# State 3 scaled by ScalarE, an input product one unit later, and z's silu ahead of xc's

## The chip, the core and the metric

The kernel runs on one core of one Trainium2 chip. The metric is device time of one execution in microseconds (us). Before the change it is 3057.08 us, the median of 3 runs (3055.82 to 3057.71).

## The reference

Two layers follow each other on x of 16 sequences x 512 positions x 256 features, all in float32. The first is a state-space (Mamba) block, with a layer norm before and after it and a residual; the second a mixture of low-rank experts. Only the first is touched. With L = 512, 512 inner channels and 16 states per channel:

```
xc, z = split(layernorm(x) @ W_in.T)              # 512 channels each
xc    = silu(causal_conv4(xc) + conv_b)
delta, B, C = split(xc @ W_x.T)                   # 64, 16, 16
delta = softplus(delta @ W_dt.T + b_dt)
h[l]  = exp(delta[l] * A) * h[l-1] + delta[l] * B[l] * xc[l]     # per channel and state
y     = sum over states of h * C  + Dp * xc
x     = x + layernorm((y * silu(z)) @ W_out.T)
```

The recurrence over l is computed as a scan.

## The kernel before

The program is unrolled: 16 sequences, one after the other, and then the experts. Within a sequence the 512 channels are 4 chunks of 128 partitions, so there are 16 x 4 = 64 units, each of them a pair of state n and chunk i. In unit 4n + i five engines do this:

- GpSimd writes `v` (u times B of state n, 4 instructions a state, line 383), for all chunks of the state at once and in time order on the partitions. `v` has two buffers, by n.
- TensorE flips `v` into `bx_ps` (channels on the partitions), and flips the finished `h` of an older unit back into one of two banks `ht_ps` (both line 808). The flip of `h` is five units behind the scan.
- ScalarE computes the decay `da` = exp(delta * A) for the unit four ahead (line 532).
- VectorE scans: `h` from `da` and `bx_ps` (line 715).
- The flipped `h` is multiplied by C and summed over the states. For the states that stand in `SHARED` ScalarE does the multiplication (line 550) into one of two buffers `part`, or for the second of them straight into `part_sum`; a DMA that GpSimd issues then adds the 1024 KB of `part` to `part_sum` (line 370). For the other states VectorE multiplies and accumulates into `y_acc` (line 701; the first of them, line 698). When a state's copy or accumulation is done, its `ht_ps` bank is free again.

Each engine runs its instructions in the order in which they are written. What belongs to the neighbouring sequences is hung on units by tables of numbers: at unit q of sequence m, `prep` does a piece of sequence m + 1 and `tail` a piece of sequence m - 1. The pieces that matter here:

- `X_IN`: at which unit TensorE starts the product of normed x with `w_in` for a chunk of xc (two matmuls in two units, line 803). One unit after its start ScalarE copies the product four times, scaled by the taps of the convolution: three into `tap` (line 450) and one into `xc` (line 452). Before it starts, the product for chunk 0 waits for the `y1` of the older sequence (VectorE, line 676).
- `CONV`: GpSimd adds the three taps of a chunk, one a unit, from unit 16 on (line 323).
- `SILU`, unit 28: ScalarE takes the silu of all xc of the next sequence and of all z of this one. The silu is in another table set than exp and ln, so there is a table load before and one after.
- `OUT`: the output product of the sequence before, on TensorE, in units 18 to 28.
- `SUM_AT`: after which step GpSimd issues the DMA of a piece (16 means: in the next sequence, after its step 0). It waits until ScalarE has written the piece and until the DMA before has landed. `LATER` leaves out the state that goes straight into `part_sum`.

The names and lines of the change: `SHARED` and `SUM_AT` at the top, `X_IN` in `mamba_phase`, and the `SILU` branch of `prep` in `scalar`.

Of the kernel before, what the change touches and what calls it, by code (L numbers as in the profile page):

```python
# [25 lines left out]
TT, MC, DC = T // P, DM // P, DI // P  # L26
# [2 lines left out]
ER, FC = E * R, FF // P  # L29
EPS = 1e-5  # L30

SHARED = ((0, 1, 6, 7, 9, 12, 14), (0, 1, 6, 7, 9, 12, 14), (0, 1, 6, 7, 9, 12, 14), (0, 1, 6, 7, 9, 12, 14))
TURNS = len(SHARED[0])
DIRECT = 1
LATER = tuple(k for k in range(TURNS) if k != DIRECT)
SUM_AT = (6, 9, 11, 12, 14, 16)
LAG = 1
YS, PS, SUMS = DC * (NS - TURNS), DC * TURNS, len(LATER)
LORA_SCALE = 2.0
# [2 lines left out]
def shared(n, i):  # L42

    return n in SHARED[i]


def on_act(n, i):

    return sum(shared(*divmod(t, DC)) for t in range(DC * n + i))
# [7 lines left out]
def turn_done(k):  # L57

    return max(on_act(SHARED[i][k], i) for i in range(DC)) + 1


def begun(count):

    return not isinstance(count, int) or count > 0
# [31 lines left out]
def mamba_phase(nc, ctx, x, w, x2_dram, consts):  # L96
# [133 lines left out]

    XN_FLIP = (1, 2)
    ACC_FLIP = (6, 7, 8, 9)
    X_IN, Z_IN = ((10, 13, 16, 20), (49, 52, 56, 58))
    OUT = (18, 19, 22, 23, 25, 26, 27, 28)
    DT_IN = (30, 31, 33, 35)
    DT = (36, 39, 42, 45)
# [30 lines left out]
    def x_bank(c):  # L267

        return c % 2 if c < 2 else 0
# [41 lines left out]
    def gpsimd(pool, ffn):  # L311
# [50 lines left out]
        def add_parts(m, n):  # L362

            for k, turn in enumerate(LATER):
                if SUM_AT[k] == n and (m < SEQS - 1 or k < SUMS - 1):
                    pool.wait_ge(part_ready, PS * m + turn_done(max(turn, DIRECT)))
# [51 lines left out]
    def scalar(act, ffn):  # L418
        early, split, run = ffn(act)

        def gate_silu(s, par):
            act.wait_ge(z_raw_ready, DC * (s + 1))
            nc.scalar.activation(zs[:, par], zs[:, par], ACT.Silu).then_inc(zs_ready, 1)
# [9 lines left out]
        def prep(s, par, q):  # L433
            if q in XN_COPY:
                k = XN_COPY.index(q)
                if begun(DC * s):
                    act.wait_ge(zin_done, DC * s)
                act.wait_ge(xn_tp, MC * s + k + 1)
                nc.scalar.activation(xn_t[:, k], side[:, k], ACT.Copy).then_inc(xn_t_ready, 1)
            for c in range(DC):  # L440
                if q == X_IN[c] + IN_COPY:

                    if begun(DC * (s - 2) + c + 1):
                        act.wait_ge(y1_done, DC * (s - 2) + c + 1)
                        act.wait_ge(u_ready, DC * (s - 1))
                    if begun(DC * s + c - 1):
                        act.wait_ge(conv_step, (TAPS - 1) * (DC * s + c - 1))
                    act.wait_ge(xin_done, DC * s + c + 1)
                    for k in range(TAPS - 1):
                        nc.scalar.activation(tap[:, c % 2, k], side[:, x_bank(c)], ACT.Copy, scale=conv_w[:, c, k:k + 1])\  # L450
                            .then_inc(tap_step, 1)
                    nc.scalar.activation(xc[:, par, c], side[:, x_bank(c)], ACT.Identity, bias=conv_b[:, c:c + 1],  # L452
                                         scale=conv_w[:, c, TAPS - 1:TAPS]).then_inc(tap_ready, 1)
                if q == Z_IN[c] + IN_COPY:

                    if begun(DC * (s - 2) + c + 1):
                        act.wait_ge(g_done, DC * (s - 2) + c + 1)
                    act.wait_ge(zin_done, DC * s + c + 1)
                    nc.scalar.activation(zs[:, par, c], side[:, 0], ACT.Copy).then_inc(z_raw_ready, 1)
            if q == SILU:  # L460
                act.wait_ge(conv_step, (TAPS - 1) * DC * (s + 1))
                nc.scalar.activation(xc[:, par], xc[:, par], ACT.Silu).then_inc(xc_ready, 1)
                if begun(s):
                    gate_silu(s - 1, 1 - par)
                nc.scalar.preload_act_table_set("natural_log_exp_and_others")
            if q == DT_COPY:
                if begun(DC * s):
                    act.wait_ge(dt_done, DC * s)
                    act.wait_ge(bc_done, s)
                act.wait_ge(dtr_done, s + 1)  # L470
                nc.scalar.activation(dt_raw[:, :], side[0:DTR + 2 * NS, 0], ACT.Copy).then_inc(dt_raw_ready, 1)
            if q == BC_COPY:
                if begun(UNITS * (s - 1)):
                    act.wait_ge(y_done, YS * (s - 1))
                    act.wait_ge(part_ready, PS * (s - 1))
                    act.wait_ge(v_ready, UNITS * (s - 1))
                act.wait_ge(bc_done, s + 1)
                nc.scalar.activation(bc[:, par].rearrange("p j n -> p (j n)"), side[:, 1, 0:TT * 2 * NS], ACT.Copy)\
                    .then_inc(bc_ready, 1)
            if q in SOFTPLUS:  # L480
                c = SOFTPLUS.index(q)
                if begun(2 * (s - 1)):
                    act.wait_ge(oproj_done, 2 * (s - 1))
                if begun(DC * (s - 1)):
                    act.wait_ge(g_done, DC * (s - 1))
                if begun(DC * s):
                    act.wait_ge(u_tp, DC * s)
                    act.wait_ge(u_ready, DC * s)
                act.wait_ge(dt_done, DC * s + c + 1)
                nc.scalar.activation(sp_abs[:, c], side[:, 0], ACT.Abs, bias=b_dt[:, c:c + 1]).then_inc(abs_ready, 1)  # L490
                nc.scalar.activation(sp_relu[:, c], side[:, 0], ACT.Relu, bias=b_dt[:, c:c + 1])\
                    .then_inc(relu_ready, 1)
                act.wait_ge(abs_ready, DC * s + c + 1)
                nc.scalar.activation(sp_abs[:, c], sp_abs[:, c], ACT.Exp, scale=-1.0).then_inc(exp_ready, 1)
                act.wait_ge(exp_ready, DC * s + c + 1)
                nc.scalar.activation(sp_abs[:, c], sp_abs[:, c], ACT.Ln, bias=one[:, 0:1]).then_inc(ln_ready, 1)

            for c in range(DC):
                if q == U_COPY[c]:

                    if begun(UNITS * (s - 1)):
                        act.wait_ge(v_ready, UNITS * (s - 1))
                    act.wait_ge(u_tp, DC * s + c + 1)
                    nc.scalar.activation(u_t[:, par, :, c * P:(c + 1) * P],
                                         side[:, 1].rearrange("p (j d) -> p j d", j=TT), ACT.Copy)\
                        .then_inc(u_t_ready, 1)
# [28 lines left out]
        def scaled(m, par, n, i):  # L535

            at = UNITS * m + DC * n + i
            scale = bc[:, par, i, NS + n:NS + n + 1]
            turn = SHARED[i].index(n)
            if turn == DIRECT:  # L540
# [1412 lines left out]
def build(nc, dram, out):  # L1953
    x2 = nc.dram_tensor("x2_between", out.shape, F32, kind="Internal").ap()
    with ExitStack() as ctx:
        consts = ctx.enter_context(consts_of(nc))
        place, sems, banks, mamba = mamba_phase(nc, ctx, dram["x"], dram, x2, consts)
        ffn = ffn_phase(nc, ctx, x2, dram, out, consts, place, sems, banks)
        block = ctx.enter_context(nc.Block())

        @block.sync
        def _(sp):
            mamba[0](sp, ffn[0])

        @block.gpsimd
        def _(pool):
            mamba[1](pool, ffn[1])

        @block.scalar
        def _(act):  # L1970
            mamba[2](act, ffn[2])

        @block.vector
        def _(dve):
            mamba[3](dve, ffn[3])

        @block.tensor
        def _(pe):
            mamba[4](pe, ffn[4])
# [40 lines left out]
```

## Time and profile before

| | us |
|---|---|
| median of 3 runs | 3057.08 |
| the profiled execution | 3058.17 |
| its span, first to last instruction | 3056.1 |
| TensorE busy | 2826.9 (92%) |
| VectorE busy | 2590.1 (85%) |
| ScalarE busy | 2015.9 (66%) |
| GpSimd busy | 1932.7 (63%) |
| first scan, last scan | 45.1, 1757.2 |
| DMAs added to `part_sum` | 95 |

The page gives busy times over the whole span. The scans end at 1758; what comes after, the experts, holds none of the instructions that the change touches. So the shares of the page mix two parts, and the first 1758 us have to be read by themselves, in a sequence of which a timeline shows each instruction. Sequences 1 to 14 are alike; the first has no older neighbour, the last no younger one.

### The profile page before, as it was taken

To read this page: it belongs to the slowest core of one execution; us is meant where nothing else is said; L and a number is where in the kernel's file an instruction comes from. 1 tells how busy PE (TensorE), PEld (TensorE's weight loads), DVE (VectorE), ACT (ScalarE), POOL (GpSimd) and SP (SyncE) were. 2 spreads that over 40 slices of the span, in tenths; PEclk is the share of its full clock that TensorE was granted. 3 is DMA by queue.
4 is the path that set the end of the run, shared out by engine and by line. 5 is a ranking of instruction groups with operands and counts; after the bars stand their busy time and mean duration, and the time that the engine had idled before them with its cause. 6 is when DMAs were issued, how large, how long until landed. Compare 5 with 4: busy or idle time off the path is not lost.

```text
span 3056.1 us, 51029 instructions
## 1 busy us (share of the span) xinstructions
PE 2826.9 (92%) x16776; PEld 2258.5 (74%) x16776; DVE 2590.1 (85%) x3648; ACT 2015.9 (66%) x3298; POOL 1932.7 (63%) x2049
## 2 busy tenths in 40 slices
PE   8898898889889888988988799999999999999997
PEld 5677677667766776776777678888888888888886
DVE  7999999999999999999999977777777777777764
ACT  7887888788788888878886644444444444444443
POOL 3778877878877787888778444444444444444444
PEclk9999999999999999999999899999999999999998
DMA  1423433343343334234324320000000000000000
GB/s 47 83 61 72 90 65 68 77 84 69 70 91 65 68 77 84 68 72 91 67 58 94 71 83 15 22 22 21 21 21 22 21 21 22 21 21 22 15 15 21
DMA packets 67151, 160.28 MB, mean 52 GB/s; under 512 B 4112, under 2 KB 53520, under 8 KB 54224
## 3 DMA queue, kind: packets, MB, share of 16 engines
q0 software_dynamic: 13680, 99.62, 16.5%
q1 hardware_dynamic: 53216, 57.41, 5.8%
q8 instruction: 142, 2.33, 0.3%
q14 instruction: 113, 0.93, 0.1%
HBM read 40.62 MB, written 16.78 MB: 19 GB/s over the span
## 4 chain that ended last, share of the span: by engine, by line
PE 38%; DVE 8%; issue 2%; ACT 2%; POOL 1%; DMA 0%; DVEq 0%; POOLq 0%; ACTq 0%
PE bx_ps L1751 19%; PE ht_ps L1751 5%; PE side L1755 5%; PE bx_ps L1755 5%; DVE h L715 1%; PE ht_ps L808 1%; DVE f_rw L1590 1%; PE bx_ps L808 1%; DVE f_a_parts L1709 1%; DVE y_acc L701 1%; DVE f_a L1703 1%; PE side L803 1%; ACT f_a_parts L1479 1%; DVE f_select L1601 1%; DVE f_top_sum L1586 1%
## 5 line engine op out<-in xcount | busy, mean ns | idle before, releaser
L715 DVE TENSOR_TENSOR_SCAN h<-da,bx_ps 128x512 f32<-128x512 f32 x1024 | 1218.2, 1206 | 73.8 <-PE ht_ps L808 34.7
L383 POOL TENSOR_SCALAR v<-u_t,bc 128x512 f32<-128x512 f32 x1024 | 715.9, 803 | 130.2 <-PE bx_ps L808 90.3
L808 PE MATMUL ht_ps<-ident,h 128*128 128x128 f32 x4096 | 631.9, 277 | 148.7 <-DVE y_acc L701 100.0
L1361 POOL TENSOR_TENSOR f_aw<-f_a,f_rw_all 128x512 f32<-128x512 f32 x256 | 336.0, 1313 | 669.3 <-DVE f_a L1703 388.9
L532 ACT ACTIVATE da<-delta,a_neg 128x512 f32<-128x512 f32 x1024 | 700.1, 719 | 5.2 <-DVE h L715 5.1
L808 PEld LDWEIGHTS bx_ps<-ident,v 128*128 128x128 f32 x4096 | 491.7, 142 | 239.0 <-issue 171.6
L808 PE MATMUL bx_ps<-ident,v 128*128 128x128 f32 x4096 | 623.4, 275 | 24.3 <-POOL v L383 24.3
L808 PEld LDWEIGHTS ht_ps<-ident,h 128*128 128x128 f32 x4096 | 462.5, 142 | 214.1 <-DVE h L715 153.6
L1709 DVE TENSOR_TENSOR f_a_parts<-f_a,f_a_parts 128x512 fp32r<-128x512 f32 x256 | 246.2, 962 | 221.0 <-ACT f_a_parts L1479 220.9
L701 DVE SCALAR_TENSOR_TENSOR y_acc<-ht_ps,bc,y_acc 128x512 f32<-128x512 f32 x512 | 370.8, 725 | 0.9 <-PE ht_ps L808 0.9
L550 ACT ACTIVATE part<-ht_ps,bc 128x512 f32<-128x512 f32 x384 | 263.1, 685 | 118.2 <-PE ht_ps L808 116.8
L1479 ACT ACTIVATE f_a_parts<-f_a 128x512 fp32r<-128x512 f32 x256 | 161.7, 632 | 263.5 <-DVE f_a L1703 137.5
L1473 ACT ACTIVATE f_silu<-bx_ps 128x512 f32<-128x512 f32 x256 | 153.0, 598 | 178.9 <-PE bx_ps L1751 100.5
L803 PE MATMUL side<-xn_t,w_in 128*128 128x512 f32 x480 | 247.8, 598 | 4.3 <-issue 4.3
L323 POOL TENSOR_TENSOR xc_zs<-xc_zs,tap 128x511 f32<-128x511 f32 x180 | 208.8, 1167 | 40.9 <-ACT xc_zs L452 35.0
L1703 DVE TENSOR_TENSOR f_a<-f_silu,bx_ps 128x512 f32<-128x512 f32 x256 | 174.7, 682 | 67.3 <-PE bx_ps L1751 47.1
L1363 POOL TENSOR_TENSOR f_aw<-f_aw 128x512 f32<-128x512 f32 x128 | 207.6, 1622 | 10.0
L1755 PEld LDWEIGHTS side<-f_w_down,f_aw_parts 128*128 128x128 f32 x1536 | 201.7, 191 | 12.2 <-DVE f_aw_parts L1690 1.3
L1463 ACT ACTIVATE f_aw_parts<-f_aw 128x512 fp32r<-128x512 f32 x128 | 80.7, 630 | 196.5 <-POOL f_aw L1363 196.5
L1751 PE MATMUL ht_ps<-f_a_parts,f_a 128*128 128x512 f32 x768 | 208.1, 406 | 2.2 <-DVE f_a_parts L1709 2.2
L1751 PE MATMUL bx_ps<-f_x_t,f_w_up 128*128 128x512 f32 x768 | 208.4, 406 | 0.3 <-ACT f_silu L1473 0.3
L1755 PE MATMUL side<-f_w_down,f_aw_parts 128*128 128x256 f32 x1536 | 204.7, 283 | 0.7 <-DVE f_aw_parts L1690 0.7
(218 smaller groups left out, 4518.9 us busy)
## 6 DMA issues: line engine op xcount, KB each, us to landing
part_sum<-part POOLq DMA_DIRECT2D x95, 1024.0 KB, 7.3
xs<-in_x SPq DMA_DIRECT2D x16, 512.0 KB, 8.2
xr<-in_x SPq DMA_DIRECT2D x16, 512.0 KB, 3.8
x_between<-xr SPq DMA_DIRECT2D x16, 512.0 KB, 2.9
f_xg<-x_between SPq DMA_DIRECT2D x16, 512.0 KB, 3.9
f_xr<-x_between SPq DMA_DIRECT2D x16, 512.0 KB, 4.9
out<-f_o SPq DMA_DIRECT2D x16, 512.0 KB, 2.9
w_in<-in_w_in SPq DMA_DIRECT2D x1, 1024.0 KB, 6.1
```

The lines of the kernel that those rows point to most:

```text
L323: nc.gpsimd.tensor_tensor(xc[:, par, c, back:T], xc[:, par, c, back:T], tap[:, c % 2, TAPS - 1 - back, 0:T - back], ALU.add).then_inc(conv ...
L383: nc.gpsimd.tensor_scalar(v[:, n % 2, j], u_t[:, par, j], bc[:, par, j, n:n + 1], 1.0, ALU.mult, ALU.mult).then_inc(v_ready, 1)
L532: nc.scalar.activation(da[:, n % 2, i], delta[:, par, i], ACT.Exp, scale=a_neg[:, i, n:n + 1])\
L550: nc.scalar.activation(to, ht_ps[i % 2], ACT.Copy, scale=scale).then_inc(part_ready, 1)
L701: nc.vector.scalar_tensor_tensor(y_acc[:, i], ht_ps[i % 2], scale, y_acc[:, i], ALU.mult, ALU.add).then_inc(y_done, 1)
L715: nc.vector.tensor_tensor_scan(h[:, n % 2, i], da[:, n % 2, i], bx_ps[i][:, :], 0.0, ALU.mult, ALU.add).then_inc(scan_done, 1)
L803: return nc.tensor.matmul(out, lhs, rhs, start=start, stop=stop)
L808: last = nc.tensor.transpose(out[:, i * P:(i + 1) * P], b, ident[:, :])
L1361: nc.gpsimd.tensor_tensor(aw[:, k], a[:, k], rw_all[par][:, k], ALU.mult).then_inc(aw_step, 1)
L1709: nc.vector.tensor_tensor(a_parts[:, k, 1], a[:, k], a_parts[:, k, 0].bitcast(F32), ALU.subtract).then_inc(al_ready, 1)
L1751: return nc.tensor.matmul(out_, lhs, rhs, start=start, stop=stop)
L1755: return nc.tensor.matmul(out_, lhs, rhs, start=start, stop=True, skip_group_check=True)
```

## The change

It does four things. State 3 joins the states that ScalarE multiplies, so that 8 of 16 are ScalarE's and 8 VectorE's in every chunk. With one more piece, 7 DMAs a sequence are issued instead of 6, and all positions are set anew: after steps 4, 5, 9, 10, 12, 15 and the next sequence's step 0. Chunk 0's input product starts at unit 11 and no longer at 10. And ScalarE takes z's silu before xc's.

```
-SHARED = ((0, 1, 6, 7, 9, 12, 14), (0, 1, 6, 7, 9, 12, 14), (0, 1, 6, 7, 9, 12, 14), (0, 1, 6, 7, 9, 12, 14))
+SHARED = ((0, 1, 3, 6, 7, 9, 12, 14),) * DC
...
-SUM_AT = (6, 9, 11, 12, 14, 16)
+SUM_AT = (4, 5, 9, 10, 12, 15, 16)
...
-    X_IN, Z_IN = ((10, 13, 16, 20), (49, 52, 56, 58))
+    X_IN, Z_IN = ((11, 13, 16, 20), (49, 52, 56, 58))
...
             if q == SILU:
+                if begun(s):
+                    gate_silu(s - 1, 1 - par)
                 act.wait_ge(conv_step, (TAPS - 1) * DC * (s + 1))
                 nc.scalar.activation(xc[:, par], xc[:, par], ACT.Silu).then_inc(xc_ready, 1)
-                if begun(s):
-                    gate_silu(s - 1, 1 - par)
                 nc.scalar.preload_act_table_set("natural_log_exp_and_others")
```

How ScalarE's instructions stand in units 11 to 17 of a sequence, before. `da` is the decay, `part_sum` the copy of state 1, a `tap` row (three instructions) and the `xc_zs` row behind it are the block of one chunk:

```order
L532 ACTIVATE da<-delta,a_neg 128x512
L550 ACTIVATE part_sum<-ht_ps,bc 128x512
L450 ACTIVATE tap<-side,conv_w 128x512 x3
L452 ACTIVATE xc_zs<-side,conv_b,conv_w 128x512
L532 ACTIVATE da<-delta,a_neg 128x512
L550 ACTIVATE part_sum<-ht_ps,bc 128x512
L532 ACTIVATE da<-delta,a_neg 128x512 x2
L450 ACTIVATE tap<-side,conv_w 128x512 x3
L452 ACTIVATE xc_zs<-side,conv_b,conv_w 128x512
```

And in the same place after the change, on to unit 20:

```order
L550 ACTIVATE part_sum<-ht_ps,bc 128x512
L450 ACTIVATE tap<-side,conv_w 128x512 x3
L452 ACTIVATE xc_zs<-side,conv_b,conv_w 128x512
L532 ACTIVATE da<-delta,a_neg 128x512 x2
L450 ACTIVATE tap<-side,conv_w 128x512 x3
L452 ACTIVATE xc_zs<-side,conv_b,conv_w 128x512
L532 ACTIVATE da<-delta,a_neg 128x512 x3
L550 ACTIVATE part<-ht_ps,bc 128x512
L450 ACTIVATE tap<-side,conv_w 128x512 x3
L452 ACTIVATE xc_zs<-side,conv_b,conv_w 128x512
L532 ACTIVATE da<-delta,a_neg 128x512
L550 ACTIVATE part<-ht_ps,bc 128x512
```

The block of chunk 0 has moved behind the last copy into `part_sum`, and copies into `part` (state 3) now stand around the block of chunk 2.

GpSimd from the first convolution step of chunk 1 to the `v` of state 7, before. `x4` are the four instructions of one `v`, the `xc_zs` rows convolution steps:

```order
L323 TENSOR_TENSOR xc_zs<-xc_zs,tap 128x511
L383 TENSOR_SCALAR v<-u_t,bc 128x512 x4
L323 TENSOR_TENSOR xc_zs<-xc_zs,tap 128x510
L323 TENSOR_TENSOR xc_zs<-xc_zs,tap 128x509
L323 TENSOR_TENSOR xc_zs<-xc_zs,tap 128x511
L323 TENSOR_TENSOR xc_zs<-xc_zs,tap 128x510
L383 TENSOR_SCALAR v<-u_t,bc 128x512 x4
L323 TENSOR_TENSOR xc_zs<-xc_zs,tap 128x509
L323 TENSOR_TENSOR xc_zs<-xc_zs,tap 128x511
L323 TENSOR_TENSOR xc_zs<-xc_zs,tap 128x510
L370 DMA part_sum<-part 128x2048
L383 TENSOR_SCALAR v<-u_t,bc 128x512 x4
```

After the change:

```order
L323 TENSOR_TENSOR xc_zs<-xc_zs,tap 128x511
L370 DMA part_sum<-part 128x2048
L383 TENSOR_SCALAR v<-u_t,bc 128x512 x4
L323 TENSOR_TENSOR xc_zs<-xc_zs,tap 128x510
L323 TENSOR_TENSOR xc_zs<-xc_zs,tap 128x509
L323 TENSOR_TENSOR xc_zs<-xc_zs,tap 128x511
L323 TENSOR_TENSOR xc_zs<-xc_zs,tap 128x510
L370 DMA part_sum<-part 128x2048
L383 TENSOR_SCALAR v<-u_t,bc 128x512 x4
L323 TENSOR_TENSOR xc_zs<-xc_zs,tap 128x509
L323 TENSOR_TENSOR xc_zs<-xc_zs,tap 128x511
L323 TENSOR_TENSOR xc_zs<-xc_zs,tap 128x510
```

The one DMA ahead of the `v` of state 7 has become two, ahead of the `v` of state 5 and of state 6.

## Rows read from the trace of the kernel before

**Rows 1.** The page, costliest groups: line, engine, operation, out<-in, count, busy, mean ns.
```profile
L701 DVE SCALAR_TENSOR_TENSOR y_acc<-ht_ps,bc,y_acc 128x512 f32<-128x512 f32 x512 | 370.8, 725 | 0.9 <-PE ht_ps L808 0.9
L550 ACT ACTIVATE part<-ht_ps,bc 128x512 f32<-128x512 f32 x384 | 263.1, 685 | 118.2 <-PE ht_ps L808 116.8
```
**Rows 2.** Timeline of TensorE where two sequences begin: start, us, engine, line, [idle before<-releaser].
```profile
785.30 0.65 PE L808 MATMUL ht_ps<-ident,h 128*128 128x128 f32 x4 [0.45 <-DVE h L715]
...
891.50 0.65 PE L808 MATMUL ht_ps<-ident,h 128*128 128x128 f32 x4 [0.45 <-DVE h L715]
```
**Rows 3.** Windows, units 8 to 23 of that sequence: length, busy of each engine, clock.
```profile
798.00:826.00 28.00, 26.80 (x181) 21.56 (x180) 26.10 (x29) 22.51 (x38) 25.41 (x30) 1.00 0.11 37
```
**Rows 4.** Timeline of all engines, units 10 to 16.
```profile
802.13 1.10 PE L803 MATMUL side<-xn_t,w_in 128*128 128x512 f32 x2 [0.27 <-issue]
...
803.80 1.22 DVE L715 TENSOR_TENSOR_SCAN h<-da,bx_ps 128x512 f32<-128x512 f32 x1 [0.64 <-PE bx_ps L808]
...
805.08 1.85 ACT L450 ACTIVATE tap<-side,conv_w 128x512 f32<-128x512 f32 x3 [0.19 <-PE side L803]
...
805.87 2.33 DVE L715 TENSOR_TENSOR_SCAN h<-da,bx_ps 128x512 f32<-128x512 f32 x2 [0.85 <-PE ht_ps L808]
...
807.47 0.74 ACT L532 ACTIVATE da<-delta,a_neg 128x512 f32<-128x512 f32 x1
...
808.93 0.63 PE L808 MATMUL ht_ps<-ident,h 128*128 128x128 f32 x4 [0.92 <-ACT part_sum L550]
...
810.99 1.22 DVE L715 TENSOR_TENSOR_SCAN h<-da,bx_ps 128x512 f32<-128x512 f32 x1 [0.37 <-PE bx_ps L808]
...
813.12 1.28 POOL L323 TENSOR_TENSOR xc_zs<-xc_zs,tap 128x511 f32<-128x511 f32 x1 [1.85 <-ACT xc_zs L452]
```
**Rows 5.** Timeline of all engines, units 18 to 25.
```profile
817.03 4.65 POOL L323 TENSOR_TENSOR xc_zs<-xc_zs,tap 128x510 f32<-128x510 f32 x4
...
819.81 0.60 PE L808 MATMUL bx_ps<-ident,v 128*128 128x128 f32 x4
...
821.54 0.60 PE L808 MATMUL bx_ps<-ident,v 128*128 128x128 f32 x4
...
821.66 2.69 POOL L383 TENSOR_SCALAR v<-u_t,bc 128x512 f32<-128x512 f32 x4
...
826.28 0.73 DVE L701 SCALAR_TENSOR_TENSOR y_acc<-ht_ps,bc,y_acc 128x512 f32<-128x512 f32 x1
826.92 1.21 DVE L715 TENSOR_TENSOR_SCAN h<-da,bx_ps 128x512 f32<-128x512 f32 x1
...
827.75 0.87 POOL L370 DMA_DIRECT2D part_sum<-part  x1
828.04 0.73 DVE L701 SCALAR_TENSOR_TENSOR y_acc<-ht_ps,bc,y_acc 128x512 f32<-128x512 f32 x1
...
828.42 2.91 POOL L383 TENSOR_SCALAR v<-u_t,bc 128x512 f32<-128x512 f32 x4
```
**Rows 6.** Timeline of ScalarE to the silu block, units 23 to 28.
```profile
825.80 3.78 ACT L532 ACTIVATE da<-delta,a_neg 128x512 f32<-128x512 f32 x6
...
832.41 1.91 ACT L462 ACTIVATE xc_zs<-xc_zs 128x2048 f32<-128x2048 f32 x1 [1.53 <-POOL xc_zs L323]
834.23 1.90 ACT L423 ACTIVATE xc_zs<-xc_zs 128x2048 f32<-128x2048 f32 x1
```
**Rows 7.** Timeline of VectorE after the silu block, units 32 to 37.
```profile
841.28 1.22 DVE L715 TENSOR_TENSOR_SCAN h<-da,bx_ps 128x512 f32<-128x512 f32 x1 [0.57 <-PE ht_ps L808]
...
848.71 1.22 DVE L715 TENSOR_TENSOR_SCAN h<-da,bx_ps 128x512 f32<-128x512 f32 x1 [0.26 <-ACT da L532]
```
**Rows 8.** Tile part_sum, DMA times, and timelines of sequence 4 round its fourth DMA.
```profile
DMA to landing us min/median/max: 6.9/7.3/9.1
...
547.80 0.87 POOL L370 DMA_DIRECT2D part_sum<-part  x1 [3.42 <-issue]
...
560.30 1.22 DVE L715 TENSOR_TENSOR_SCAN h<-da,bx_ps 128x512 f32<-128x512 f32 x1 [1.71 <-PE ht_ps L808]
```

## The prediction
> **What bounds the kernel now.** I read the page's groups first, for the two instructions that change hands: an accumulation of VectorE into `y_acc` lasts 0.725 us, a scaling by ScalarE into `part` 0.685 us [rows 1]. Then the timeline. A sequence has 64 units, one scan each; I number them from 0, so that unit 4n + c is chunk c of state n and a step is four units. The first flip of `h` in a new sequence stands at 785.30 and the next one at 891.50 [rows 2], so a sequence takes 106.2 us; this one, 785 to 891, is the one I work in. The reader is to see in the two rows that both are released by a scan of VectorE.
>
> No single engine bounds the sequence. In the stretch 798 to 826, units 8 to 23, TensorE is busy for 26.80 of 28.00 us, VectorE for 26.10 and GpSimd for 25.41, at a granted clock of 1.00 [rows 3]. The waits in it tell the order of the limits. In units 10 to 15 VectorE stands idle three times for TensorE, 0.64, 0.85 and 0.37 us, together 1.86 [rows 4]. Two causes can be read there: TensorE itself waits 0.27 us before an input product, and later 0.92 us for ScalarE's copy into `part_sum`, because a block of three `tap` copies (from 805.08) stood ahead of that copy on ScalarE [rows 4]. From unit 16 to 27 VectorE does not wait at all: accumulation to accumulation is 828.04 - 826.28 = 1.76 us. TensorE, with a product in the unit, needs 821.54 - 819.81 = 1.73 us for the same unit [rows 5]. So VectorE leads as the bound by 0.03 us a unit and no more. Later, ScalarE waits 1.53 us for GpSimd's last convolution step before the wide silu [rows 6], runs without a pause afterwards, and VectorE then waits 0.57 us behind a late `ht_ps` and 0.26 us for a late `da` [rows 7].
>
> **The change part by part.**
>
> State 3 goes from VectorE to ScalarE. Each sequence loses 4 accumulations, and one of them takes 826.92 - 826.28 = 0.64 us of VectorE's queue [rows 5]: 4 x 0.64 = 2.56 us, or 16 x 2.56 = 41 us if VectorE alone were the bound. They fall in units 17 to 20. There TensorE has a product in each unit and needs 1.73 us where VectorE would then need 1.76 - 0.64 = 1.12. So the stretch itself gives back almost none of it: VectorE catches up with TensorE and waits for it. ScalarE gets 4 x 0.685 = 2.74 us more in the same four units, with a tap block at unit 17 behind the first of them. Two of the flips that wait for those copies (there are two `ht_ps` banks) can be late: I estimate 0.4 us at unit 20.
>
> The input product of chunk 0 goes from units 10 and 11 to 11 and 12, and its tap block on ScalarE from unit 11 to 12, now behind the last copy into `part_sum`. TensorE's 0.27 and 0.92 us waits lose their cause: the y1 results that the product waits for are a unit old by then, and the copy no longer stands behind the taps. The product still has to be done, one unit later, so the 1.86 us of idle time need not go as a whole; bounds 0 and 1.86.
>
> How far both together reach is set by GpSimd's chain, which is nearly full. It waited 1.85 us for the taps of chunk 1, until 813.12 [rows 4]. Chunk 0's taps will end about 0.3 us later than now (their product ends in unit 12, but unit 12 comes early), chunk 1's some 1.7 us earlier, as ScalarE has the copies behind it and TensorE lost its waits. So the 1.85 us go, 0.3 come in, and two issues of accumulating DMAs enter this stretch (they are now after steps 4 and 5). An issue delays the next GpSimd instruction by 828.42 - 827.75 = 0.67 us [rows 5]. The `v` of state 6 then ends at 824.35 - 1.85 + 0.3 + 2 x 0.67 = 824.1, where 824.35 is its end now, 821.66 + 2.69 [rows 5]. Behind it a flip (0.60) and about 0.2 of signalling let the scan of unit 24 start at 825.0 at best, against 826.92 now: a gain of 1.9 us. From TensorE's side it may gain its own idle time of the stretch, 28.00 - 26.80 = 1.2 [rows 3], plus what VectorE now stands behind it, so neither bound is far. I take 1.9 us; ends 0 (GpSimd absorbs everything) and 2.56 + 1.86 = 4.4 (both edits in full).
>
> z's silu ahead of xc's. The wait of 1.53 us for the convolution stays, but the z silu of 1.90 us [rows 6] now runs inside it, as it needs nothing of that sequence step. ScalarE leaves the block up to 1.5 us earlier; xc's silu may start some 0.3 us late, and what waits for it, the delta products of units 30 onward, has time. The same two table loads remain, one on each side. VectorE can use of this only what it now waits for later: 0.57 + 0.26 = 0.83 [rows 7]. I take 0.8; ends 0 and 1.5.
>
> Seven DMAs instead of six. They are issued after steps 4, 5, 9, 10, 12, 15 and step 0 of the next sequence. Each waits until the one before has landed, 6.9 to 9.1 us after its issue, with a median of 7.3 [rows 8]. Behind the waiting issue stands the next `v` on GpSimd, for which TensorE and then VectorE wait. What that costs the trace shows once, at 547.80: an issue waited 3.42 us (the pair after steps 11 and 12), and twelve microseconds later VectorE stood idle for 1.71 us [rows 8]. That pair disappears. The new pair, after steps 4 and 5, has a `v` (2.69), four convolution steps (817.03 to 821.66: 4.63) and the issue itself (0.67) between its two issues, 8.0 us [rows 5]. So the median landing is in time and the slow ones cost up to 1.1 us: I put 0.1 us a sequence; ends 0 and 1.1. The other new pairs are further apart.
>
> The Trainium skill (DMA: Bandwidth & Descriptors, section "Anatomy of one DMA — SWDGE (gpsimd) path") gives 2.0 us plus the bytes over 436 GB/s for a DMA issued from GpSimd: an estimate of 4.4 us for these 1024 KB. By that no pair 8.0 us apart would ever wait, the 0.1 us would be nothing and the sum 1.4 us lower. The rows here say 7.3 and up to 9.1, and their time decides.
>
> The sum for an inner sequence: -1.9 - 0.8 + 0.1 = -2.6 us. For the 14 of them 36.4. The first has no gate, output or accumulator work from an earlier sequence and the last no next sequence to prepare; they only lose the accumulations, of which I take 2.0 us each: 4.0. The stall after 547.80 goes: 1.7. Together 42.1 us. The profiled execution took 3058.17 us (its span of 3056.1 and 2.1 around it): 3058.2 - 42.1 = 3016.1. The timed runs' median, 3057.08, is 1.1 lower. I predict 3016 us.
>
> **The rivals.**
>
> TensorE and ScalarE hold more than I think. For it: the 1.73 against 1.76 us, and 2.74 us more on ScalarE in units that also hold tap blocks. Then the first two edits give 0.7 and the silu 0.5, or 1.2 us a sequence: 14 x 1.2 + 2 x 1.5 = 20 us, 3038 us. Against it: ScalarE has the whole idle time of 28.00 - 22.51 = 5.5 us in that stretch [rows 3].
>
> The change does not reach the end. GpSimd's two extra issues (1.34) and taps that come 0.3 later eat the 1.85 us, and ScalarE's silu comes early where the next `v` is late anyway. Gain 0.2 us a sequence: 3055 us. For it: GpSimd is busy 25.41 of 28.00 us. Against it: then VectorE's 0.83 us behind ScalarE [rows 7] would still have to stay.
>
> Slower: the second DMA of the new pair waits for state 3's last scaled piece, which ScalarE gives only at unit 20, after the tap block of unit 17, and the `v` of state 6 stands behind that wait. It decides if that `v` ends after about 826.1 (826.92 less the flip and signalling). With a wait of 3.42 us, as at 547.80, it ends at 824.1 + 3.4 = 827.5 and each sequence loses 1.4 us: 14 x 1.4 = 20, 3078 us. For it: ScalarE gave 0.92 us too late once in this stretch. Against it: the issue comes after four convolution steps, near 820.8 (824.1 - 2.69 - 0.67), and I get the piece by 820.3: chunk 1's taps end near 811.4, then come 6 decays of 3.78 / 6 = 0.63 [rows 6], a tap block of 807.47 - 805.08 = 2.4 [rows 4] and 4 copies of at most 0.685 [rows 1].
>
> **How the numbers follow.** Forecast (3003 to 3032) 0.62; TensorE and ScalarE hold (3032 to 3051) 0.18; not reaching the end 0.07; slower 0.10; and 0.03 for more than forecast. About 0.2%, 6 us, is what a measurement of this kernel can tell from no change: faster 0.62 + 0.18 + 0.03 = 0.83, same 0.07, slower 0.10. The range for 8 in 10 takes the forecast's whole width and the larger part of the first rival: 3002 to 3047.
>
> **What the profile after would show.** Accumulations at line 701: 448 instead of 512; accumulating DMAs: 111 instead of 95. Right: the distance of those two flips is 103 to 104 us; the three idle times of VectorE in units 10 to 15 are mostly gone and small waits for `bx_ps` or `ht_ps` appear in units 17 to 22; the convolution wait of 1.85 us and ScalarE's 1.53 us before the silu are gone; GpSimd's second DMA of the new pair waits under 1 us. Wrong: a GpSimd wait of over 2 us before that DMA, a convolution that still waits for its taps, or a distance above 105 us.

## The result, and the profile after

The changed kernel takes 3020.15 us, the median of 4 runs (3018.01 to 3021.01), against 3056.99 for the kernel before beside it: a ratio of 0.9879, 95% interval 0.9862 to 0.9896. The prediction was 3016, range 3002 to 3047. The profiled execution's span is 3019.0 us, 37.1 less than before. It has 448 accumulations at line 701 and 111 accumulating DMAs, as foretold.

To see where the 37.1 us come from I measured, in both traces, the time from the start of the scan of a step's first unit to that of the next step's, as a mean over sequences 1 to 14. The sequences are numbered from 0, and the one of the prediction is sequence 7; the row for sequence 15 goes to the end of its last scan.

| us | before | after | difference |
|---|---|---|---|
| steps 2 + 3 | 14.36 | 12.83 | -1.53 |
| steps 4 + 5 | 14.15 | 14.88 | +0.72 |
| steps 7 to 9 | 20.12 | 18.88 | -1.24 |
| step 13 | 5.34 | 5.12 | -0.22 |
| a whole sequence | 106.70 | 104.43 | -2.27 |
| sequence 0 | 99.8 | 99.0 | -0.8 |
| sequence 15, scans | 119.7 | 115.3 | -4.4 |

14 x 2.27 + 0.8 + 4.4 = 37.0: all but 0.1 us of the difference lies in the scans. The row that stands out is steps 4 and 5. That is where VectorE has 4 accumulations less, and it got longer.

The prediction named two flips, those round sequence 7. After the change they stand at:

```profile
770.78 0.66 PE L808 MATMUL ht_ps<-ident,h 128*128 128x128 f32 x4 [0.45 <-DVE h L715]
...
875.97 0.66 PE L808 MATMUL ht_ps<-ident,h 128*128 128x128 f32 x4 [0.45 <-DVE h L715]
```

That is 105.2 us, which the prediction had called a sign of being wrong (above 105). In sequence 7, as in three more of the inner 14, GpSimd's second DMA waits for a late landing (below). The rows from here on come from sequence 3, one of the other ten, so they show the change without that wait. The same two flips there, as [rows 2]:

```profile
353.45 0.66 PE L808 MATMUL ht_ps<-ident,h 128*128 128x128 f32 x4 [0.45 <-DVE h L715]
...
457.35 0.66 PE L808 MATMUL ht_ps<-ident,h 128*128 128x128 f32 x4 [0.45 <-DVE h L715]
```

The distance is 103.9 us, where it was 106.2 in the kernel before, in sequence 3 as in sequence 7. Busy times of units 8 to 23 (length, then TensorE, its weight loads, VectorE, ScalarE, GpSimd, each with its count), as [rows 3]:

```profile
366.50:394.00 27.50, 26.71 (x179) 21.15 (x178) 24.40 (x26) 25.14 (x42) 26.42 (x31) 1.00 0.44 101
```

VectorE is busy for 24.4 of 27.5 us, where it was 26.1 of 28.0. ScalarE went from 22.5 to 25.1 and GpSimd from 25.4 to 26.4. Three engines, TensorE, ScalarE and GpSimd, are now each busy for over 25 us of this stretch.

Units 10 to 16 on VectorE, and the start of chunk 0's product on TensorE and ScalarE's copies there, as [rows 4]:

```profile
372.62 1.22 DVE L715 TENSOR_TENSOR_SCAN h<-da,bx_ps 128x512 f32<-128x512 f32 x1 [0.23 <-PE ht_ps L808]
374.01 1.22 DVE L715 TENSOR_TENSOR_SCAN h<-da,bx_ps 128x512 f32<-128x512 f32 x1 [0.18 <-PE bx_ps L808]
```

```profile
370.68 1.02 PE L803 MATMUL side<-xn_t,w_in 128*128 128x512 f32 x2
372.70 0.69 ACT L550 ACTIVATE part_sum<-ht_ps,bc 128x512 f32<-128x512 f32 x1
373.56 1.85 ACT L450 ACTIVATE tap<-side,conv_w 128x512 f32<-128x512 f32 x3 [0.17 <-PE side L803]
```

The three idle times of 0.64, 0.85 and 0.37 us have become 0.23 and 0.18. The product starts without a wait, and no row of TensorE from 368.5 to 381.9 has one. The last copy into `part_sum` now ends before the tap block begins. GpSimd's chain from there to the `v` of state 6 (as the GpSimd rows of [rows 4, 5]):

```profile
376.16 4.89 POOL L323 TENSOR_TENSOR xc_zs<-xc_zs,tap 128x511 f32<-128x511 f32 x4 [0.77 <-ACT xc_zs L452]
381.00 0.89 POOL L370 DMA_DIRECT2D part_sum<-part  x1
381.67 2.93 POOL L383 TENSOR_SCALAR v<-u_t,bc 128x512 f32<-128x512 f32 x4
384.33 4.87 POOL L323 TENSOR_TENSOR xc_zs<-xc_zs,tap 128x510 f32<-128x510 f32 x4
389.15 0.88 POOL L370 DMA_DIRECT2D part_sum<-part  x1
389.80 2.95 POOL L383 TENSOR_SCALAR v<-u_t,bc 128x512 f32<-128x512 f32 x4
```

The wait of 1.85 us for chunk 1's taps is gone: four convolution steps run in one row. Two DMA issues have come in. From 376.16 to 392.75 GpSimd never stops.

TensorE and VectorE in units 18 to 24:

```profile
385.85 0.63 PE L808 MATMUL ht_ps<-ident,h 128*128 128x128 f32 x4 [0.54 <-ACT part L550]
...
392.80 0.65 PE L808 MATMUL bx_ps<-ident,v 128*128 128x128 f32 x4 [0.25 <-POOL v L383]
393.29 0.60 PE L808 MATMUL ht_ps<-ident,h 128*128 128x128 f32 x4
```

```profile
381.10 3.68 DVE L715 TENSOR_TENSOR_SCAN h<-da,bx_ps 128x512 f32<-128x512 f32 x3
386.51 1.22 DVE L715 TENSOR_TENSOR_SCAN h<-da,bx_ps 128x512 f32<-128x512 f32 x1 [1.73 <-PE ht_ps L808]
...
393.93 1.22 DVE L715 TENSOR_TENSOR_SCAN h<-da,bx_ps 128x512 f32<-128x512 f32 x1 [0.62 <-PE ht_ps L808]
```

VectorE runs three scans without an accumulation between them and then stands still for 1.73 us at unit 20, for the flip of `h` that TensorE could only start at 385.85, after ScalarE's second copy of state 3. At unit 24 it waits again, for the flip that follows the late `bx_ps`.

ScalarE at the silus, as [rows 6]:

```profile
396.95 1.28 ACT L423 ACT_TABLE_LOAD   x1
398.24 1.91 ACT L423 ACTIVATE xc_zs<-xc_zs 128x2048 f32<-128x2048 f32 x1
400.06 1.90 ACT L464 ACTIVATE xc_zs<-xc_zs 128x2048 f32<-128x2048 f32 x1
```

No wait stands between the two any more; z's silu (line 423) fills it. In sequence 7, where the landing was late, ScalarE still waits 0.82 us there for GpSimd's last convolution step.

### The profile page after: what moved, and what is told of

It is laid out like the page before. It is cut to its first block, busy times and chain, and to the rows that moved or that the text cites. A ratio compares the mean times of both kernels' runs of the same rounds, so it can differ in the third digit from the quotient of the medians.

```text
span 3019.0 us, 51061 instructions
## 1 busy us (share of the span) xinstructions
PE 2819.3 (93%) x16776; PEld 2255.5 (75%) x16776; DVE 2551.7 (85%) x3584; ACT 2049.9 (68%) x3362; POOL 1947.7 (65%) x2065
## 4 chain that ended last, share of the span: by engine, by line
PE 39%; DVE 7%; ACT 2%; issue 2%; POOL 1%; DMA 1%; POOLq 0%; DVEq 0%; ACTq 0%
PE bx_ps L1751 19%; PE ht_ps L1751 5%; PE side L1755 5%; PE bx_ps L1755 5%; PE ht_ps L808 1%; DVE h L715 1%; DVE f_rw L1590 1%; DVE f_a_parts L1709 1%; PE bx_ps L808 1%; PE side L803 1%; DVE f_a L1703 1%; DVE y_acc L701 1%; ACT f_a_parts L1479 1%; ACT da L532 1%; DVE f_select L1601 1%
## 5 line engine op out<-in xcount | busy, mean ns | idle before, releaser
L532 ACT ACTIVATE da<-delta,a_neg 128x512 f32<-128x512 f32 x1024 | 709.9, 724 | 1.8 <-DVE h L715 1.6
L550 ACT ACTIVATE part<-ht_ps,bc 128x512 f32<-128x512 f32 x448 | 311.5, 695 | 120.9 <-PE ht_ps L808 120.1
L701 DVE SCALAR_TENSOR_TENSOR y_acc<-ht_ps,bc,y_acc 128x512 f32<-128x512 f32 x448 | 324.7, 725 | 1.7 <-PE ht_ps L808 1.6
```

The lines of the kernel that those rows point to most:

```text
L532: nc.scalar.activation(da[:, n % 2, i], delta[:, par, i], ACT.Exp, scale=a_neg[:, i, n:n + 1])\
L550: nc.scalar.activation(to, ht_ps[i % 2], ACT.Copy, scale=scale).then_inc(part_ready, 1)
L701: nc.vector.scalar_tensor_tensor(y_acc[:, i], ht_ps[i % 2], scale, y_acc[:, i], ALU.mult, ALU.add).then_inc(y_done, 1)
```

## The experiments

Each run is timed beside the kernel before on the same chip: e1 to e4 on one, e5 to e10 on a second, e11 to e13 on a third. The step lengths are again means over sequences 1 to 14 of the profiled run.

| run | median us | ratio to before, 95% interval | steps 2+3 | 4 | 5 | 7 to 9 | sequence |
|---|---|---|---|---|---|---|---|
| e1_product | 3033.26 | 0.9924 (0.9911 to 0.9938) | 12.80 | 7.08 | 7.08 | 20.20 | 105.14 |
| e2_silu | 3035.37 | 0.9934 (0.9922 to 0.9947) | 14.37 | 7.08 | 7.08 | 18.78 | 105.42 |
| e3_state | 3065.11 | 1.0028 (1.0017 to 1.0039) | 14.38 | 7.09 | 7.62 | 20.60 | 107.40 |
| e4_product_silu | 3011.72 | 0.9856 (0.9842 to 0.9869) | 12.78 | 7.08 | 7.08 | 18.78 | 103.71 |
| e5_dma_later | 3015.23 | 0.9869 (0.9856 to 0.9883) | 12.82 | 7.15 | 6.95 | 19.37 | 104.08 |
| e6_out_later | 3042.62 | 0.9956 (0.9943 to 0.9968) | 12.83 | 7.25 | 7.81 | 20.41 | 106.11 |
| e8_left_out | 3001.99 | 0.9823 (0.9810 to 0.9837) | 12.82 | 6.30 | 6.95 | 19.38 | 103.41 |
| e10_taps_earlier | 3022.98 | 0.9894 (0.9879 to 0.9909) | 13.03 | 7.49 | 6.95 | 19.37 | 104.67 |
| e11_dmas_behind | 3024.11 | 0.9889 (0.9874 to 0.9904) | 12.83 | 7.15 | 6.95 | 19.88 | 104.49 |
| e12_after_again | 3021.87 | 0.9885 (0.9870 to 0.9900) | 12.82 | 7.15 | 7.58 | 18.90 | 104.37 |
| e13_product_silu_again | 3011.03 | 0.9853 (0.9836 to 0.9869) | 12.79 | 7.08 | 7.08 | 18.78 | 103.82 |

**Which edit brings the gain: e1 to e4.** The three edits one by one, and the two small ones together.

```diff
 # e1_product: the kernel before with
-    X_IN, Z_IN = ((10, 13, 16, 20), (49, 52, 56, 58))
+    X_IN, Z_IN = ((11, 13, 16, 20), (49, 52, 56, 58))
 # e2_silu: the kernel before with gate_silu ahead of xc's silu, as in the change
 # e3_state: the kernel before with
+SHARED = ((0, 1, 3, 6, 7, 9, 12, 14),) * DC
+SUM_AT = (4, 5, 9, 10, 12, 15, 16)
 # e4_product_silu: the edits of e1 and e2
```

> The kernel before with chunk 0's input product at unit 11 instead of 10, and nothing else. Theory P (the gain comes from the product and the silu; state 3's move brings nothing, as TensorE, ScalarE and GpSimd hold units 17 to 24): about 1.5 us less in steps 2 and 3 of each inner sequence, as in the trace after, 14 x 1.5 = 21 us, 3036 us. Theory S (state 3's move is the source, the other two edits only make room for it): under 6 us, 3051 us or more, since VectorE then holds units 16 to 27 at 1.76 us a unit and what is gained before is lost in front of them.

> The kernel before with z's silu ahead of xc's, and nothing else. Theory P: ScalarE waits 1.53 us for the convolution today and would run z's silu in it; steps 7 to 9 lose about 1.2 us as in the trace after, 14 x 1.2 = 17 us, 3040 us. Theory S: what ScalarE gains there is worth at most the 0.83 us that VectorE waits later, and it returns in step 10 or 11: under 6 us, 3051 us or more.

> The kernel before with state 3 on ScalarE and the seven DMA positions of the change, the product at unit 10 and the silus in the old order. Theory P: GpSimd still waits for the taps and has two DMA issues more ahead of the v of state 6; steps 4 and 5 stay at 14.2 us or get longer, 3055 to 3066 us. Theory S: VectorE loses 2.56 us in each of 16 sequences and most of it shows: 3025 to 3035 us.

> The kernel before with the product at unit 11 and z's silu first, but state 3 on VectorE and six DMAs. Theory P: both gains add up, 14 x (1.5 + 1.2) = 38 us, 3019 us, and as steps 4 and 5 keep their 14.2 us instead of the 14.9 of the changed kernel, perhaps another 5 to 10 less: 3009 to 3019, not slower than the changed kernel. Theory S: without state 3's move it stays above 3040 us.

Measured against 3055.9 us: the product alone -22.6, the silu alone -20.5, state 3's move alone +9.2, product and silu together -44.2. Theory P holds on all four, theory S on none. The parts nearly add up: -22.6 - 20.5 = -43.1 against -44.2, and with +9.2 -33.9 against the change's -36.8. In e1 VectorE's waits of units 10 to 15 are those of the changed kernel:

```profile
795.45 1.22 DVE L715 TENSOR_TENSOR_SCAN h<-da,bx_ps 128x512 f32<-128x512 f32 x1 [0.23 <-PE ht_ps L808]
796.84 1.22 DVE L715 TENSOR_TENSOR_SCAN h<-da,bx_ps 128x512 f32<-128x512 f32 x1 [0.17 <-PE bx_ps L808]
```

In e2 the product is at its old place, steps 2 and 3 are as long as before, and the silus run one after the other:

```profile
822.95 1.91 ACT L423 ACTIVATE xc_zs<-xc_zs 128x2048 f32<-128x2048 f32 x1
824.77 1.90 ACT L464 ACTIVATE xc_zs<-xc_zs 128x2048 f32<-128x2048 f32 x1
```

In e3 GpSimd still waits for chunk 1's taps, and has the two issues on top:

```profile
818.29 1.28 POOL L323 TENSOR_TENSOR xc_zs<-xc_zs,tap 128x511 f32<-128x511 f32 x1 [1.85 <-ACT xc_zs L452]
819.50 0.89 POOL L370 DMA_DIRECT2D part_sum<-part  x1
```

**What VectorE's work is worth: e8.** State 3 is multiplied and added by nobody, and TensorE does not wait for it; its term is missing from y.

```diff
 # the kernel of e4 with
+LEFT_OUT = 3
-YS, PS, SUMS = DC * (NS - TURNS), DC * TURNS, len(LATER)
+YS, PS, SUMS = DC * (NS - TURNS - 1), DC * TURNS, len(LATER)
...
-                        if not shared(t // DC, t % DC):
+                        if not shared(t // DC, t % DC) and t // DC != LEFT_OUT:
```

> The kernel before with the product at unit 11 and z's silu first, and state 3 multiplied and added by no engine (its scan and both flips stay; so one of 16 states is missing from y). VectorE then has the 4 accumulations less as in the changed kernel, and neither ScalarE nor the DMAs get anything more. If VectorE's work is what a sequence costs, it shows whole against that kernel with state 3 on VectorE (3011.7 us): 16 x 2.56 = 41 us, 2971 us. If TensorE holds units 16 to 23 at 1.73 us each, VectorE can only take up what it stands behind TensorE: 0.3 to 0.8 us a sequence, 2999 to 3007 us.

3001.99 us, 9.7 below e4 (on another chip; by the two ratios 0.33%, 10 us), not 41. TensorE's rows, the first and the last of the seven `bx_ps` flips of units 18 to 24:

```profile
789.60 0.60 PE L809 MATMUL bx_ps<-ident,v 128*128 128x128 f32 x4
...
800.03 0.60 PE L809 MATMUL bx_ps<-ident,v 128*128 128x128 f32 x4
```

One every 1.74 us, 10.43 us for the six intervals, without a wait. VectorE, with nothing but scans there, stands behind it:

```profile
789.61 2.32 DVE L716 TENSOR_TENSOR_SCAN h<-da,bx_ps 128x512 f32<-128x512 f32 x2
792.43 1.22 DVE L716 TENSOR_TENSOR_SCAN h<-da,bx_ps 128x512 f32<-128x512 f32 x1 [0.49 <-PE ht_ps L809]
```

So of 2.56 us of removed work steps 4 and 5 return 14.15 - 13.25 = 0.90, even where no other engine pays for it; the rest is TensorE's. And 0.6 of the 0.90 go again in steps 7 to 9 (19.38 against 18.78), where ScalarE's `da` comes late: an inner sequence is 0.3 us shorter than in e4. In the spans of the two runs, 10.4 us apart, the 14 inner sequences have 4.3 and the last one alone 6.0, where no next sequence is prepared.

**Where GpSimd enters: e5 and e11.**

```diff
 # e5_dma_later: the changed kernel with
+SUM_AT = (4, 6, 9, 10, 12, 15, 16)
 # e11_dmas_behind: the changed kernel with
+SUM_AT = (6, 7, 9, 10, 12, 15, 16)
```

> The changed kernel with its second DMA of a sequence after step 6 instead of 5, so ahead of the v of state 7 and no longer of state 6. Theory G (GpSimd's chain of taps, convolution, two DMA issues and v sets when unit 24 may scan): the v of state 6 ends at least 0.67 us earlier in every sequence and does not wait for a slow landing (0.85 to 1.28 us in 4 of the 14 inner ones); step 5 falls from 7.7 to about 7.0 us, 14 x 0.7 = 10 us, 3010 us. Theory T (TensorE, with a product in each of units 16 to 23, and ScalarE's late copies hold it): only the slow landings go, 4 us, 3016 us.

> The changed kernel with its first two DMAs of a sequence after steps 6 and 7 instead of 4 and 5: none is issued ahead of the v of states 5 and 6. If ScalarE's four copies of state 3 hold step 4, it stays at 7.17 us as in the run with only the second DMA later, and the time stays within 4 us of that run's 3015 us (or above it, since the second DMA then waits for the first one's landing ahead of the v of state 8). If the issue ahead of the v of state 5 holds step 4, it falls to about 6.3 us, the length it has where state 3 is left out, and the time falls below 3008 us.

In e5 step 5 falls from 7.72 to 6.95, as theory G had it, but the time is the one that theory T gave. The second issue is gone from ahead of the `v` of state 6 (the second row below), and so are the waits for slow landings.

```profile
798.77 0.89 POOL L370 DMA_DIRECT2D part_sum<-part  x1
...
806.95 2.69 POOL L383 TENSOR_SCALAR v<-u_t,bc 128x512 f32<-128x512 f32 x4
...
813.04 0.87 POOL L370 DMA_DIRECT2D part_sum<-part  x1
```

Against the changed kernel (on another chip) the time falls by 5 us and not by 10, since steps 7 to 9 give back 0.49 us of it (19.37 against 18.88). VectorE's row there, the scan of unit 37, and ScalarE's table load before the silus:

```profile
814.73 1.28 ACT L423 ACT_TABLE_LOAD   x1
...
832.33 1.22 DVE L715 TENSOR_TENSOR_SCAN h<-da,bx_ps 128x512 f32<-128x512 f32 x1 [0.50 <-ACT da L532]
```

ScalarE did not come any earlier. Its table load stands 43.66 us after the sequence's first scan (at 771.07), and in sequence 3 of the changed kernel 43.64 (396.95 - 353.31). From there to the decay of unit 37 it runs without a gap in both, so unit 37 scans 61.26 and 61.24 us after that first scan. Sequence 3, which nothing disturbs, is 103.90 us long in both kernels. So the issue ahead of the `v` of state 6 costs nothing by the end of such a sequence. What e5 saves is in the main the late landings: the four sequences of the changed kernel with one are 0.8 to 1.3 us longer than 103.90.

In e11 no DMA is issued ahead of the `v` of state 5 either, and step 4 stays at 7.15: the scan of unit 20 waits as long as with it (1.35 us in e5).

```profile
803.97 1.22 DVE L715 TENSOR_TENSOR_SCAN h<-da,bx_ps 128x512 f32<-128x512 f32 x1 [1.34 <-PE ht_ps L808]
```

So step 4 is ScalarE's: it is 6.30 us where state 3 is left out and 7.15 where ScalarE has to copy it, with the DMAs ahead of the `v` or not. The median of e11, 3024.11, is above e5's and no better than the changed kernel's on the same chip (e12): its second DMA follows the first by about 7.5 us or more in every inner sequence, a whole landing, and the `v` of state 8 stands behind it.

**What holds unit 20: e6 and e10.**

```diff
 # e6_out_later: the changed kernel with
-    OUT = (18, 19, 22, 23, 25, 26, 27, 28)
+    OUT = (22, 23, 24, 25, 26, 27, 28, 29)
-    O_COPY = (22, 29)
+    O_COPY = (26, 30)
 # e10_taps_earlier: e5 with
-    X_IN, Z_IN = ((11, 13, 16, 20), (49, 52, 56, 58))
+    X_IN, Z_IN = ((11, 13, 15, 20), (49, 52, 56, 58))
```

> The changed kernel with the output product of the older sequence at units 22 to 29 instead of 18, 19, 22, 23, 25 to 28, and ScalarE's copies of it at 26 and 30 instead of 22 and 29: TensorE has no product in units 18 and 19. If TensorE alone holds units 16 to 23, steps 4 and 5 get up to 1.7 us shorter, 14 x 1.7 = 24 us, 2996 us. If ScalarE's copies behind the tap block (they end 0.5 us after TensorE wants the bank at unit 20) and GpSimd's v of state 6 hold them, nothing comes of it: 3017 to 3025 us.

> As the run with the later second DMA, and chunk 2's product at unit 15 instead of 16: its tap block on ScalarE comes at unit 16, ahead of state 3's first copy, and no longer between the first and the second. If ScalarE's late second copy holds the scan of unit 20 (TensorE waits 0.53 us for it at 803.19 in the changed kernel), step 4 falls by about 0.5 us, 14 x 0.5 = 7 us below the run with the later DMA. If TensorE's products hold it, the product at unit 15 is one that unit 17 no longer has, and the end of unit 20 stays: within 3 us of that run.

e6 leaves TensorE free in units 18 and 19, and step 4 is 7.25 us, no shorter. Its rows show what TensorE then meets at unit 20:

```profile
810.46 0.66 PE L808 MATMUL bx_ps<-ident,v 128*128 128x128 f32 x4 [1.63 <-POOL v L383]
811.66 0.63 PE L808 MATMUL ht_ps<-ident,h 128*128 128x128 f32 x4 [0.54 <-ACT part L550]
```

It waits 1.63 us for the `v` of state 5 and 0.54 for ScalarE's copy. So relief for TensorE alone is worth nothing there. That the run is 22 us slower than the changed kernel, and not equal as I had expected, comes from steps 7 to 9 (20.41 against 18.88). ScalarE's first copy of o now stands at unit 26 and waits for the product that was moved back, so the silu block behind it starts late: 45.42 us after the sequence's first scan, against 43.98 in sequence 7 of the changed kernel. The statistics of o then wait for ScalarE's second copy.

```profile
822.70 0.60 ACT L515 ACTIVATE o<-side 128x512 f32<-128x512 f32 x1 [2.14 <-PE side L803]
...
833.86 0.43 DVE L682 BATCH_NORM_STATS2 stats<-o 128x6 f32<-128x256 f32 x1 [0.45 <-ACT o L515]
```

e10 went against my expectation: step 4 got longer, 7.49, and the run slower than e5 by 8 us on the same chip. ScalarE's rows, and TensorE's flips of units 19 and 20:

```profile
798.48 1.88 ACT L450 ACTIVATE tap<-side,conv_w 128x512 f32<-128x512 f32 x3
...
800.85 0.79 ACT L532 ACTIVATE da<-delta,a_neg 128x512 f32<-128x512 f32 x1
801.46 0.75 ACT L550 ACTIVATE part<-ht_ps,bc 128x512 f32<-128x512 f32 x1
802.03 0.79 ACT L532 ACTIVATE da<-delta,a_neg 128x512 f32<-128x512 f32 x1
802.64 0.76 ACT L550 ACTIVATE part<-ht_ps,bc 128x512 f32<-128x512 f32 x1
```

```profile
802.35 0.63 PE L808 MATMUL ht_ps<-ident,h 128*128 128x128 f32 x4 [1.15 <-ACT part L550]
802.82 1.03 PE L803 MATMUL side<-w_out,work_b 128*128 128x256 f32 x4
...
804.12 0.60 PE L808 MATMUL ht_ps<-ident,h 128*128 128x128 f32 x4
```

ScalarE runs without a gap either way. With the block first, the first copy comes later, and the second at the same time: 802.64 here and 802.72 in e5, in sequences that begin at 771.01 and 771.07. TensorE now waits 1.15 us for the first copy, at unit 19, and has a product and a flip to do before the flip of unit 20, which starts at 804.12. In e5 it started at 803.62, right behind the second copy. So the wait moved from the second copy to the first, and unit 20 scans half a microsecond later.

**A version that beats both: e4 again, e13, beside e12.**

> The changed kernel once more, beside the next one on the same chip: 3016 to 3024 us.

> The kernel before with only the product at unit 11 and z's silu first, once more beside the changed kernel. If state 3's move costs time, as the run with it alone says (9 us), this one is 6 to 10 us below the changed kernel on the same chip; if the difference seen so far (3011.7 against 3020.2, on different chips) was the chip's, they are within 3 us.

On one chip: 3021.87 us for the changed kernel, 3011.03 for the kernel before with the product and the silu alone, 10.8 us less. State 3's move costs time in this kernel, alone (e3) and together with the other two edits. Only in the last sequence, which prepares no next one, does it save: 119.2 us in e4, 117.2 in e13, 115.3 and 115.4 with the move.

## Why the prediction was right, and which steps were not

The time was 4 us above the predicted 3016, and the sign and the size were right. In the span 37.1 us went, where the sum had 42.1. That it came so near is in part luck: over 14 sequences the first two edits with their DMAs were put 13.9 us too high (1.9 - 0.1 against 0.81), and the silu 6.2, the stall 1.4 and the ends 1.2 us too low. By its steps:

- **The product one unit later** was right in its mechanism: both of TensorE's waits lost their cause and 1.86 us of idle time fell to 0.41. Alone it brings 14.36 - 12.80 = 1.56 us a sequence (e1). I had not priced it by itself. Which of the two waits weighs more was not tried.
- **State 3's move** was right in the main in what I wrote of TensorE: "the stretch itself gives back almost none of it". e8 shows 0.90 of 2.56 us in these steps and 0.3 in the whole sequence. I had counted it as part of a gain, and it is a loss: with ScalarE's copies (0.85 in step 4, e11 against e8) and the DMA issue and late landings ahead of the `v` of state 6 (0.77 in step 5, changed kernel against e5) steps 4 and 5 get 0.72 longer. Of a delay there I had only the 0.4 us that I put at unit 20.
- **The failed step is the joint gain of 1.9 us for these two**; it was 28.52 - 27.70 = 0.81. Three terms of that sum were mis-sized. I let the scan of unit 24 follow the end of `v` by 0.9 us, one flip and signalling; in sequence 3 it is 393.93 - 392.75 = 1.18, because that scan does not wait for `bx_ps` but for the flip of `h` that stands behind it on TensorE (393.29), which frees the buffer of `h`. The four convolution steps and the issue took 389.80 - 384.33 = 5.47 and not 5.30. And the `v` right behind that issue lasted 2.95 and not 2.69, as [rows 5] already showed behind an issue (2.91). From the predicted 824.1 and 825.0, that is 39.0 and 39.9 us after the sequence's start at 785.1, it became 39.4 and 40.6.
- **The silu first** was taken at 0.8 us and brought 1.24 in steps 7 to 9, 1.34 alone (e2). I had capped it with VectorE's waits of 0.57 and 0.26 [rows 7], and the second was a low one. In the kernel before, the scan of unit 37 waits 0.52 us or more in the 13 other inner sequences. In sequence 3, for one:

```profile
421.37 1.22 DVE L715 TENSOR_TENSOR_SCAN h<-da,bx_ps 128x512 f32<-128x512 f32 x1 [0.52 <-ACT da L532]
```

  In e2 twelve of the 14 have neither wait.
- **The new pair of DMAs** was taken at 0.1 us. In 4 of the 14 inner sequences the first landed after 8.5 to 8.9 us and the second had to wait; one of them, in sequence 7:

```profile
807.84 0.89 POOL L370 DMA_DIRECT2D part_sum<-part  x1 [1.28 <-PE bx_ps L808]
808.49 2.96 POOL L383 TENSOR_SCALAR v<-u_t,bc 128x512 f32<-128x512 f32 x4
```

  Step 5 is 7.42 to 7.45 us in the other ten and 7.72 in the mean, so this costs 0.3 us a sequence. The landings themselves were as [rows 8], 6.9 to 9.2 with a median of 7.3. The estimate of 4.4 us from the Trainium skill (DMA: Bandwidth & Descriptors, "Anatomy of one DMA — SWDGE (gpsimd) path") would have had no wait; the trace does not agree, with its median of 7.3.
- **The stall of sequence 4** went with its pair, as said, and so did two smaller ones, in sequences 8 and 13, that I had not looked for: step 13 fell from 5.34 to 5.12, 14 x 0.22 = 3.1 us against 1.7. **The ends** were taken at 2.0 us each and were 0.8 and 4.4.

Of the rivals, the first (TensorE and ScalarE hold more) is near on the first two edits, 0.7 us against the measured 0.81, and wrong on the silu, 0.5 against 1.24, and so on the sum. The slower one did not happen: the copy of state 3 was there before the DMA's turn, and only landings held it. What steps 7 to 9 take back in e5 and e8 is ScalarE's queue: its table load before the silus stands at the same place in e5 and the changed kernel, and at 42.81 us after the first scan in e4 and in e8 (sequence 7). A shorter step 4 or 5 on VectorE did not move it. Its last waits ahead of the silus in e5 are for TensorE's products (0.50 and 0.36 us); which of those would have to move was not tried.

## What to carry to other kernels

Before work is moved off the busiest engine, read the spacing of the next one in the same units: VectorE's 1.76 us against TensorE's 1.73 said that 0.64 us of removed work could return a few hundredths a unit and, once, the distance that VectorE stood behind TensorE. e8 shows 0.90 of 2.56 us at that spot. Then follow the engine that is nearly full to the end of the round: of those 0.90 us, 0.3 were left there. Two waits that stood beside the bound, each readable in one row, were worth more than the four accumulations a sequence taken off VectorE: a copy behind a block that nobody needed yet, and a long instruction that could run inside a wait. A change of several edits is best timed edit by edit; here one of them took back a fifth of what the others brought.

## What the runs showed of the hardware that I had not expected

Where ScalarE runs without a gap, the recorded length of its decay is 0.72 us in one place and 0.79 in another (e10's rows above; up to 0.81 in e6), while the distance from one instruction to the next stays: from copy to decay 0.57, from decay to copy 0.61 or 0.62. The place with 0.72, in the kernel after:

```profile
404.95 0.72 ACT L532 ACTIVATE da<-delta,a_neg 128x512 f32<-128x512 f32 x1
405.56 0.68 ACT L550 ACTIVATE part<-ht_ps,bc 128x512 f32<-128x512 f32 x1
406.13 0.73 ACT L532 ACTIVATE da<-delta,a_neg 128x512 f32<-128x512 f32 x1
```

The length of a record is no price there; the distance is. And the accumulating DMAs landed as before (6.9 to 9.2 us, where it was 6.9 to 9.1) although there were 111 instead of 95 of them, at 59 GB/s instead of 52 over the span.
